# Block-softmax attention: another slot for the query and key projections, and one group of value matmuls in each slot

**Trace summary.** How to read it: one execution, slowest core, us unless ns; L and a number is a source line. 1 busy time by engine, 2 the same in 40 slices (tenths; PEclk the granted TensorE clock), 3 DMA queues, 4 the chain that set the end, 5 groups by cost and what they waited for, 6 DMA issues and landing times. The chain is left out here.

```text
span 2883.0 us, 43516 instructions
## 1 busy us (share of the span) xinstructions
PE 2406.8 (83%) x15040; PEld 1797.6 (62%) x15040; DVE 2240.9 (78%) x4544; ACT 1587.8 (55%) x2685; POOL 1306.6 (45%) x909
## 2 busy tenths in 40 slices
PE   5992199923899999999999999999999999318993
PEld 3552188822677777777777777777777777217883
DVE  5527477743989988988988988988988987646774
ACT  3431033332677777777777777777777776103334
POOL 0104434410555555555555555555555555353442
PEclk8995599965999999999999999999999999558997
DMA  3540156623342342343343343333343330015664
GB/s 91 184 146 31 47 184 189 189 87 93 75 102 69 75 102 74 75 95 75 80 94 77 75 92 79 80 89 81 75 94 77 80 87 15 22 40 168 188 194 137
DMA packets 154298, 281.57 MB, mean 98 GB/s; under 512 B 31292, under 2 KB 96706, under 8 KB 154080
## 3 DMA queue, kind: packets, MB, share of 16 engines
q1 hardware_dynamic: 144992, 261.92, 34.1%
q0 software_dynamic: 9088, 16.88, 1.7%
HBM read 118.67 MB, written 63.31 MB: 63 GB/s over the span
## 5 line engine op out<-in xcount | busy, mean ns | idle before, releaser
L1588 POOL TENSOR_TENSOR b_prob<-b_prob,b_weight 128x1024 f32<-128x1024 f32 x512 | 958.3, 1903 | 887.6 <-DVE b_weight L1564 887.6
L1535 DVE TENSOR_REDUCE b_bmax<-b_score 128x16 f32<-128x1024 f32 x512 | 616.1, 1203 | 124.3 <-PE b_score L1411 124.1
L1496 ACT ACTIVATE b_prob<-b_score,b_neg_m 128x1024 f32<-128x1024 f32 x512 | 570.9, 1115 | 124.0 <-DVE b_neg_m L1543 124.0
L1486 ACT ACTIVATE b_pT<-b_turn 128x512 f32<-128x512 f32 x1024 | 554.1, 597 | 119.0 <-PE b_turn L1422 116.0
L1522 DVE TENSOR_REDUCE b_bsum<-b_prob 128x16 f32<-128x1024 f32 x512 | 616.8, 1205 | 0.0
L1411 PE MATMUL b_score<-b_KH,b_QS 128*128 128x512 f32 x1024 | 492.5, 481 | 51.7 <-issue 37.6
L1422 PE MATMUL b_turn<-ident,b_prob 128*128 128x128 f32 x4096 | 531.1, 273 | 1.0 <-ACT b_pT L1486 1.0
L1422 PEld LDWEIGHTS b_turn<-ident,b_prob 128*128 128x128 f32 x4096 | 477.9, 141 | 72.0 <-issue 4.2
L1391 PE MATMUL b_acc<-b_pT,b_V 128*64 128x256 f32 x4096 | 498.5, 385 | 0.0
L1411 PE MATMUL b_score<-b_KL,b_QS 128*128 128x512 f32 x1024 | 405.6, 396 | 0.0
L1391 PEld LDWEIGHTS b_acc<-b_pT,b_V 128*64 128x64 f32 x4096 | 271.0, 136 | 154.1 <-issue 42.9
(11 more groups left out here) (198 smaller groups left out, 2634.0 us busy)
## 6 DMA issues: line engine op xcount, KB each, us to landing
f_e_w<-f_weights SPq DMA_DIRECT2D x78, 776.0 KB, 4.5
f_sorted<-zeros SPq DMA_DIRECT2D x86, 387.0 KB, 5.7
b_KH<-b_k_high SPq DMA_DIRECT2D x128, 256.0 KB, 4.3
b_KL<-b_k_low SPq DMA_DIRECT2D x128, 256.0 KB, 5.2
b_hb<-b_hT SPq DMA_DIRECT2D x32, 512.0 KB, 5.1
b_QS<-b_q_high SPq DMA_DIRECT2D x64, 256.0 KB, 3.5
b_QS<-b_q_low SPq DMA_DIRECT2D x64, 256.0 KB, 4.2
f_e_z<-f_sorted SPq DMA_DIRECT2D x78, 129.0 KB
```

The costliest lines, as they stand in the source:

```text
L1486: act.activation(pT[k][h][:], turn[h][:], ACT.Copy).then_inc(evac, 1)
L1496: act.activation(prob[r % 4][k][:], score[k % 2][:], ACT.Exp, bias=neg_m[r % 2][:, k:k + 1]).then_inc(prob_ready, 1)
L1535: maxima = chain.mark(dve.tensor_reduce(bmax[r % 2][:, k, :], score[k % 2][:].rearrange("p (n c) -> p n c", c=KV_BLOCK), AX, ALU.max))
L1588: pool.tensor_tensor(tile, tile, weight[r % 2][:, k, :].unsqueeze(2).to_broadcast([P, NB, KV_BLOCK]), ALU.mult).then_inc(scaled, 1)
```

**Starting point.**

| what | us |
|---|---|
| time, median of 3 (lowest 2880.12) | 2884.58 |
| the profiled execution, its own time | 2884.73 |
| its span in the profile | 2883.0 |
| TensorE (PE) matmul busy | 2406.8 (83%) |
| VectorE (DVE) busy | 2240.9 (78%) |
| ScalarE (ACT) busy | 1587.8 (55%) |
| GpSimd (POOL) busy | 1306.6 (45%) |

**Computes.**

```python
# x = layernorm(x), Wq, Wk, Wv: 128 x 1024, 16 heads of 64
q, k, v = (split_heads(x @ W) for W in (Wq, Wk, Wv))
def step(carry, kv):                       # one block of 64 keys
    o, m, l = carry
    s = einsum('bhnqd,bhkd->bhnqk', qb, kj) * scale
    m_new = maximum(m, s.max(-1)); p = exp(s - m_new[..., None])
    alpha = exp(m - m_new); l_new = alpha * l + p.sum(-1)
    o_new = (alpha[..., None] * o + einsum('bhnqk,bhkd->bhnqd', p, vj)) / l_new[..., None]
    return (o_new, m_new, l_new), None
x = x + merge_heads(o) @ Wo
```

**Modification.**

- Queries and keys of the next pair are projected in slots 0 and 1 of a pair, not in slots 1 and 2; values stay in slot 3.
- The value matmuls of a group (four parts kp of 4 matmuls) were issued as parts 0 and 1 at k = 2 of the slot that transposes the group, and parts 2 and 3 at k = 0 of the next one. Now all four are issued at k = 0 of the next slot. For that pT of k = 0 gets a second buffer, and ScalarE's copies wait for other value matmuls.
- VectorE takes the block sums of tile k - 2 at tile k, not of k - 1, so that two of a group's four sums fall to k = 0 of the next slot.

```diff
-        pT = [[sb(f"pT{k}{h}", [P, HALF]) for h in range(2)] for k in range(GT)]
+        pT_first = [[sb(f"pT0{i}{h}", [P, HALF]) for h in range(2)] for i in range(2)]
+        pT_rest = [[sb(f"pT{k}{h}", [P, HALF]) for h in range(2)] for k in range(1, GT)]
+
+        def pT(g, k):
+            return pT_rest[k - 1] if k else pT_first[g % 2]
...
-            return {0: None, 1: ("qk", i, par, n), 2: ("qk", i, par, 2 + n), 3: ("v", i, par, n)}[rr % GPP]
+            return {0: ("qk", i, par, n), 1: ("qk", i, par, 2 + n), 2: None, 3: ("v", i, par, n)}[rr % GPP]
...
-                                             pT[kp][h][:, kk * QT * P:(kk + 1) * QT * P],
+                                             pT(g, kp)[h][:, kk * QT * P:(kk + 1) * QT * P],
...
                         if k == 0 and before:
-                            pv(g - 1, (gr - 1) % 8, 2)
-                            pv(g - 1, (gr - 1) % 8, 3)
-                        if k == 2 and finish:
-                            pv(g, gr, 0)
-                            pv(g, gr, 1)
+                            for kp in range(GT):
+                                pv(g - 1, (gr - 1) % 8, kp)
...
+                            if r % GPP == 0:
+                                qk_proj(i + 1, nxt, k - 2)
                             if r % GPP == 1:
-                                qk_proj(i + 1, nxt, k - 2)
-                            if r % GPP == 2:
                                 qk_proj(i + 1, nxt, k)
...
-                                if before:
-                                    act.wait_ge(pv_done, 4 * g + k - 3)
-                                act.activation(pT[k][h][:], turn[h][:], ACT.Copy).then_inc(evac, 1)
+                                if g >= (1 if k else 2):
+                                    act.wait_ge(pv_done, 4 * g + k - 3 if k else 4 * g - 7)
+                                act.activation(pT(g, k)[h][:], turn[h][:], ACT.Copy).then_inc(evac, 1)
...
                             m_i = chain.mark(dve.tensor_tensor_scan(flat(run_max), flat(first_low), flat(bmax[nr % 2]), 0.0, ALU.add, ALU.max))
+                            block_sums(n, nr, GT - 2)
                             block_sums(n, nr, GT - 1)
...
-                        if k > 0 and scores:
-                            block_sums(sl, r, k - 1)
+                        if k > 1 and scores:
+                            block_sums(sl, r, k - 2)
```

**Effect.** Run time went down by 2.5%.

The kernel after takes 2810.25 us (median of 8 runs, 2808.34 to 2813.43) against 2883.5 us before: ratio 0.9751, 95% interval 0.974 to 0.9762. That is 73 us less. One execution of the kernel before took 3778.44 us, far from all others, and is in no ratio.

A forecast was written before the change was run, and what follows sets the result against it. The prediction took TensorE as the bound, busy 196.0 of 200 us, with VectorE close behind at 181.2. Savings of 40 and 42 us make 82, less 20 given back leaves about 62 us: 2822 us, range 2795 to 2858.

The forecast's parts named there:

- Step 1: At each pair's start, TensorE's 1.30 us wait for the transfer of the new keys vanishes: 31 pairs, 40 us.
- Step 2: In every slot, TensorE saves one entry into and exit from a group of value matmuls: 0.33 x 127 = 42 us.
- Step 3: Behind the first score tile, 32 value matmuls run about 3.7 us; 20 us given back for slots where VectorE ends last.
- The rival of the forecast: Long stretch starves VectorE, each slot 0.5 us longer, 40 us at pairs' starts still won: about 2905 us; no separate chance.

**Why the prediction was right, and which terms were off.**

The forecast was 2822 us with a range of 2795 to 2858, and 2810 us came. It took two terms off TensorE's path, 40 and 42 us, and gave 20 us back.

**Main cause.** Two costs of TensorE's own path went together. The first is the wait for the DMA of the next pair's keys: 1.2 us idle (1.46 us by the starts) in each of 31 pairs. Moving the projections alone gives 33 us, and holding the DMA back in the finished kernel brings the same stall back and costs 19 us. The second is a switch into and out of the value matmuls, 0.3 us a slot: splitting the group again, with nothing else changed, costs 26 us. Each needed the other: moved alone the projections give 33 us and the grouping alone 11 us, in sum 44, together 73. And the grouping pays only with VectorE's block sums moved along: with them one tile earlier, as before, the finished kernel is 48 us slower (by ratios, since these runs were on another chip), and its ratio to the kernel before, 0.9916, is worse than that of the projections moved alone, 0.9884.

**Step 1, the stall is a transfer and vanishes, 40 us: right.** No idle time is left before a pair's first score. By the starts that is 1.46 us a pair, 45 us; the forecast went by one row's 1.30 us of idle time.

**Step 2, one switch fewer in each slot, 0.33 us x 127 = 42 us: right.** One more entry and exit with the same matmuls measured 0.31 us (5.11 against 4.80 us). The two slots of a pair with q or k projections are 0.38 us shorter each, and the slot with the value projection about 0.27 us beyond its stall. In the slot without a projection the shorter path is there too, but a new wait takes it up: the slot takes 12.08 us before and after.

**Step 3, 20 us given back because VectorE cannot follow: too large, and of another engine.** What came back is that one wait, 0.34 us in 32 slots, 11 us. With the value matmuls gone from between two score tiles, a score tile waits for its buffer. With 0.6 us less work on VectorE in each slot this wait stayed as it was; by the times in the trace it is for ScalarE's exponential, which no run tested. VectorE's own wait in that slot, 0.29 us before the output projection, stood there before the change as well (1.15 us from transposes to projection before, 1.16 after). No row led to the size of 20 us; that the sum came within 12 us of the time is in part luck.

**What the prediction did not see: the shift of the block sums carries much of the gain.** It counted the two block sums as work that fits into the long stretch, and put no price on their absence. With the sums taken one tile earlier the finished kernel has ratio 0.9916 against 0.9751. VectorE stands 1.03 us behind the value matmuls, and the work moved out of the stretch makes a q or k projection wait 0.45 us, twice a pair. The rival of the forecast, that the long stretch starves VectorE and each slot grows by 0.5 us, is what happens in three of the four slots without this part: they are 0.33 to 0.44 us longer than before the change.

**Why the grouping alone gave so little.** The slot with the value projection hides the DMA of the keys. This takes 13 us from its first issue to the first score, before the change and with the grouping alone, so the time saved there became stall: 37.6 us of idle time at the pairs' starts rose to 53.1. In eight of these stalls TensorE's clock fell as well, at 1.6 us each, in an execution 15 us slower than the median.

**Why the projections alone gave 33 us and not 45.** The stall was gone, but the slot without a projection grew by 0.34 us, 11 us in sum: its output projection came 1.50 us after the transposes, not 1.15. In the finished kernel it is 1.16 us again.

**What to carry to other kernels.**

When a slot hides a transfer, make the room for the transfer first and shorten the slot second; in the other order the saving turned into the wait here. When matmuls are gathered into one long stretch, find the engine that is fed between them and move as much of its work into that stretch as it lasts: here, with VectorE busy 194 of 200 us, one block sum left out of the stretch cost 0.44 to 0.71 us in three of four slots. Before such an engine is called full, look for instructions of it that take much longer in some places than in others: 60 us of VectorE's busy time here was a scan that waited for GpSimd. And where a view says "issue" before the first use of a tile that a DMA fills, compare it with the distance from the DMA's first issue: here 13.1 us before and 12.9 us in the kernel with the DMA held, and 0.09 us from the last landing to the first use in both.

**What the runs showed of the hardware.**

- TensorE's granted clock fell after pauses of 1.81 to 2.55 us in an otherwise busy stretch, and not each time. With the grouping alone, after a pause of 1.90 us that ended at 1514.90 us, the granted clock from 1516.40 to 1519.50 us is 0.64, a mix of the two levels 1.2 and 2.4 GHz; scores come 0.43 us apart where they come 0.23 us apart otherwise, and the slow stretch costs 1.6 us (7.15 us from the pair's first score to the score behind the value matmuls, 5.57 us in pairs at the full clock). Eight of 31 pairs had this. After a pause of 2.22 us in another pair of the same run the clock stayed at 1.00, and in the kernel before, with pauses of 0.62 to 1.80 us, it stayed at 1.00 in every pair between 765 and 2380 us. Why it falls after one pause and not after a longer one stays open. The Trainium skill, "TensorE: Matmul & The Clock Gate", section "Wait — 56ns, not 53.3ns?", gives 426.7 ns and 215.7 ns between matmuls of 512 columns at the two clocks; the first agrees with the 0.43 us here, the second is a little below the 0.23 us.
- Busy time of TensorE's matmuls hides waits. The kernel after is busy 199.1 of 200 us and still has the 0.34 and 0.29 us waits of the slot without a projection inside; the busy sum fell from 2406.8 to 2364.1 us at the same 15040 matmuls. The Trainium skill, "Trainium Kernel Development and Optimization", section "Performance Expectations", calls matmul busy time a bad metric for how close a kernel is to roofline, because matmuls are pipelined; the trace agrees in that the busy row hides waits and falls with no matmul fewer. Distances between starts told more here.
- The eight DMAs of a deal are issued one after the other from one queue, from 1526.85 to 1535.09 us in the run with the deal held, the first three in 0.46 to 0.62 us each and the others in 1.2 to 1.3 us. One lands 4.4 to 4.9 us after its issue by the page's medians; the last starts 7.0 us behind the first and has landed 5.8 us later. The issue takes more of the 13 us than the landing.
- VectorE's scan with two inputs in SBUF stood behind GpSimd: it took 0.28 us when no GpSimd operation ran, and otherwise ended 0.14 to 0.15 us after the running one, up to 1.56 us long in the kernel after. VectorE's block sums, with one such input, took 1.2 us beside GpSimd's work and without it.
